# Query and key parts stored per sequence in DRAM, loaded as whole rows with the head dimension as the outermost index

## The edit

Both DRAM tensors get the sequence as an index ahead of the channel, so that a channel's row of one sequence is whole; the columns of Wq and Wk are put in the order (dimension, head) on the host, so that the 16 heads of one dimension lie side by side. A load takes one transfer for each query part, broadcast into its copies, and one for the key parts that go with it. The stores are cut in two, one for each chunk of 128 channels. The three rows of maxima go in one transfer.

```diff
-                        sp.dma_start(dram["k_parts"][part].rearrange("(c p) s -> p c s", p=P)[:, :, some],
-                                     k_parts[:, part, :, some]).then_inc(s["stored"], 16)
+                        for c in range(CC):
+                            sp.dma_start(dram["k_parts"][part, seqs, c * P:(c + 1) * P, :].rearrange("b p s -> p b s"),
+                                         k_parts[:, part, c, some].rearrange("p (b s) -> p b s", s=S2)).then_inc(s["stored"], 16)
...
-LOADED = 16 * (2 * len(TERMS) + 1)
+LOADED = 16 * (2 * PARTS + 1)
...
-    for r, (of_q, of_k) in enumerate(TERMS):
-        rows = slice(r * HD, (r + 1) * HD)
-        sp.dma_start(q_pack[rows, :, :], dram["q_parts"][of_q].rearrange("(h d) t -> d h t", d=HD)
-                     [:, :, bass.ds(b * T, T)]).then_inc(came, 16)
-        sp.dma_start(k_pack[rows, :, :], dram["k_parts"][of_k].rearrange("(h d) s -> d h s", d=HD)
-                     [:, :, bass.ds(b * S2, S2)]).then_inc(came, 16)
+    first = 0
+    for part in range(PARTS):
+        copies = PARTS - part
+        rows = slice(first * HD, (first + copies) * HD)
+        sp.dma_start(q_pack[rows, :, :], dram["q_parts"][part, b].rearrange("(d o h) t -> d o (h t)", o=1, d=HD)
+                     .to_broadcast([HD, copies, H * T])).then_inc(came, 16)
+        sp.dma_start(k_pack[rows, :, :], dram["k_parts"][0:copies, b].rearrange("r (d h) s -> d r (h s)", d=HD)).then_inc(came, 16)
+        first += copies
...
-                        sp.dma_start(dram["q_parts"][part].rearrange("(c p) t -> p c t", p=P)[:, :, bass.ds(g * GN, GN)],
-                                     q_parts[i][:, part]).then_inc(s[f"out{i}"], 16)
+                        for c in range(CC):
+                            sp.dma_start(dram["q_parts"][part, g * GB:(g + 1) * GB, c * P:(c + 1) * P, :].rearrange("b p t -> p b t"),
+                                         q_parts[i][:, part, c, :].rearrange("p (b t) -> p b t", b=GB)).then_inc(s[f"out{i}"], 16)
...
-                    for part in range(PARTS):
-                        sp.dma_start(q_pack[b % SLOTTED][Q_ROWS + part:Q_ROWS + part + 1, :, :],
-                                     top_t[part * H:(part + 1) * H, :]).then_inc(s["top_in"], 16)
+                    sp.dma_start(q_pack[b % SLOTTED][Q_ROWS:Q_ROWS + PARTS, :, :], top_t[:]).then_inc(s["top_in"], 16)
...
-    dram["q_parts"] = nc.dram_tensor("q_parts", [PARTS, C, N], BF16, kind="Internal").ap()
-    dram["k_parts"] = nc.dram_tensor("k_parts", [PARTS, C, B * S2], BF16, kind="Internal").ap()
+    dram["q_parts"] = nc.dram_tensor("q_parts", [PARTS, B, C, T], BF16, kind="Internal").ap()
+    dram["k_parts"] = nc.dram_tensor("k_parts", [PARTS, B, C, S2], BF16, kind="Internal").ap()
...
+    def by_dimension(w):
+        return np.ascontiguousarray(w.T.reshape(C, H, HD).transpose(0, 2, 1).reshape(C, C))
...
-        "Wq": np.ascontiguousarray(a["L0_xattn_Wq"].T),
-        "xWk": np.ascontiguousarray(a["L0_xattn_Wk"].T),
+        "Wq": by_dimension(a["L0_xattn_Wq"]),
+        "xWk": by_dimension(a["L0_xattn_Wk"]),
```

More of the change, by code:

```diff
@@ L241, in _ @@
                         sp.wait_ge(s[ready], done)
-                        sp.dma_start(dram["k_parts"][part].rearrange("(c p) s -> p c s", p=P)[:, :, some],
-                                     k_parts[:, part, :, some]).then_inc(s["stored"], 16)
+                        for c in range(CC):
+                            sp.dma_start(dram["k_parts"][part, seqs, c * P:(c + 1) * P, :].rearrange("b p s -> p b s"),
+                                         k_parts[:, part, c, some].rearrange("p (b s) -> p b s", s=S2)).then_inc(s["stored"], 16)
                 sp.wait_ge(s["w_o1_in"], 16)
-                sp.wait_ge(s["stored"], 16 * (1 + STORES * (1 + PARTS)))
+                sp.wait_ge(s["stored"], 16 * (1 + STORES * (1 + PARTS * CC)))
             @block.gpsimd
@@ L970, in _ @@
                     if g == 1:
-                        sp.wait_ge(s["out0"], 16 * PARTS)
+                        sp.wait_ge(s["out0"], 16 * PARTS * CC)
                         sp.wait_ge(s["ones"], 2 * SLOTTED)
@@ L976, in _ @@
                     if g == 3:
-                        sp.wait_ge(s["out1"], 16 * PARTS)
+                        sp.wait_ge(s["out1"], 16 * PARTS * CC)
                         load_rows(sp, dram, q_pack[2], k_pack[2], 2, s["rows_in"])
@@ L980, in _ @@
                         load_rows(sp, dram, q_pack[3], k_pack[3], 3, s["rows_in"])
-                sp.wait_ge(s["out0"], 16 * PARTS * G // 2)
+                sp.wait_ge(s["out0"], 16 * PARTS * CC * G // 2)
                 sp.wait_ge(s["rows_in"], LOADED_BEFORE * LOADED)
                 sp.wait_ge(s["attention_in"], 2 * 16)
-                sp.wait_ge(s["out1"], 16 * PARTS * G // 2)
+                sp.wait_ge(s["out1"], 16 * PARTS * CC * G // 2)
             def wait_stored(eng, g, i):
                 if not isinstance(g, int) or g >= 2:
-                    eng.wait_ge(s[f"out{i}"], (g - i) * (16 * PARTS // 2))
+                    eng.wait_ge(s[f"out{i}"], (g - i) * (16 * PARTS * CC // 2))
             @block.gpsimd
@@ L1273, in rows_of_maxima @@
                     wait(dve, s["top_tr"], b)
-                    wait(dve, s["top_in"], b, 16 * PARTS, 16 * PARTS - 1, back=1)
+                    wait(dve, s["top_in"], b, 16, 15, back=1)
                     dve.tensor_copy(top_t[:], top_bank[0:PARTS * H, 0:T]).then_inc(s["top_t"], 1)
@@ L1344, in logits @@
                     if p == 0:
-                        wait(pe, s["top_in"], b, 16 * PARTS, 16 * PARTS - 1)
+                        wait(pe, s["top_in"], b, 16, 15)
                     if p < 2:
```

## The program it belongs to

```python
# src = ctx_1024 (16, 120, 256), tgt = layernorm(x) (16, 256, 256), H = HD = 16
q = (tgt @ Wq.T).reshape(b, t, H, HD).transpose(0, 2, 1, 3)
k = (src @ Wk.T).reshape(b, s, H, HD).transpose(0, 2, 1, 3)
v = (src @ Wv.T).reshape(b, s, H, HD).transpose(0, 2, 1, 3)
scores = jnp.einsum('bhtd,bhsd->bhts', q, k) / np.sqrt(HD)
scores = jnp.where(mask, scores, -jnp.inf)
attn = jax.nn.softmax(scores, axis=-1)
out = jnp.einsum('bhts,bhsd->bhtd', attn, v)
out = out.transpose(0, 2, 1, 3).reshape(b, t, d) @ Wo.T
```

## Baseline

| | before |
|---|---|
| time, median of 3 runs (range) | 975.72 us (973.95 to 976.16) |
| the profiled execution's own time | 976.13 us |
| its span | 974.3 us |
| TensorE busy | 787.0 us (81%) |
| VectorE busy | 694.0 us (71%) |
| ScalarE busy | 551.3 us (57%) |
| DMA packets, of those under 512 B | 79,689, 30,379 |

### Profiler output for the unedited kernel

How to read it: one execution, slowest core, us unless ns; L and a number is a source line. 1 busy time by engine, 2 the same in 40 slices (tenths; PEclk the granted TensorE clock), 3 DMA queues, 4 the chain that set the end, 5 groups by cost and what they waited for, 6 DMA issues and landing times. The chain is left out here.

```text
span 974.3 us, 14880 instructions
## 1 busy us (share of the span) xinstructions
PE 787.0 (81%) x5200; PEld 600.7 (62%) x5200; DVE 694.0 (71%) x1112; ACT 551.3 (57%) x867; POOL 128.5 (13%) x100
## 2 busy tenths in 40 slices
PE   4745999999739999999995673499988984985898
PEld 3634888888528778888884331266666642442897
DVE  1372899989686768676754872677888846995797
ACT  1445999986545555445543452155555553775994
POOL 1000000000022201222205950000000002330000
PEclk9976999999869999999997787599999996997899
DMA  9520000000020000000005399859999500000012
GB/s 249 171 72 31 0 1 1 1 1 1 0 97 2 1 0 0 0 0 0 0 1 145 99 139 167 139 52 109 118 118 107 46 2 6 1 0 1 22 65 87
DMA packets 79689, 49.89 MB, mean 51 GB/s; under 512 B 30379, under 2 KB 79019, under 8 KB 79275
## 3 DMA queue, kind: packets, MB, share of 16 engines
q1 hardware_dynamic: 79635, 49.19, 32.3%
HBM read 33.37 MB, written 15.40 MB: 50 GB/s over the span
## 5 line engine op out<-in xcount | busy, mean ns | idle before, releaser
L865 PE MATMUL c_ps_h<-c_xk,c_wk 128*128 128x512 f32 x384 | 97.7, 404 | 19.0 <-DVE c_xk L804 9.6
L1255 DVE TENSOR_REDUCE a_top<-a_ps_s 128x4 f32<-128x480 f32 x128 | 78.5, 651 | 28.4 <-PE a_ps_s L1337 27.0
L865 PEld LDWEIGHTS c_ps_h<-c_xk,c_wk 128*128 128x128 f32 x384 | 69.8, 191 | 44.6 <-DVE c_square L830 20.5
L1236 ACT ACTIVATE a_probs<-a_ps_p 120x512 f32<-120x512 f32 x128 | 70.1, 590 | 42.7 <-PE a_ps_p L1351 42.5
L873 PE MATMUL c_ps_o<-c_wv,c_squares 128*128 128x256 f32 x768 | 94.2, 284 | 0.0
L873 PEld LDWEIGHTS c_ps_o<-c_wv,c_squares 128*128 128x128 f32 x768 | 92.7, 192 | 0.1
L1337 PE MATMUL a_ps_s<-k_pack,q_pack 97*128 97x120 bf16 x512 | 52.7, 232 | 33.0 <-PEq L953 19.2
L1683 PE MATMUL o_ps<-w_out,o_hi 128*128 128x256 f32 x256 | 62.9, 287 | 16.3 <-DVE o_lo L1651 16.2
L757 ACT ACTIVATE c_square<-c_ps_h 128x512 f32<-128x512 f32 x64 | 38.3, 598 | 60.9 <-PE c_ps_h L865 58.1
L1337 PEld LDWEIGHTS a_ps_s<-k_pack,q_pack 97*128 97x128 bf16 x512 | 35.9, 104 | 55.7 <-issue 30.5
L1683 PE MATMUL o_ps<-w_out,o_lo 128*128 128x256 f32 x256 | 61.8, 283 | 0.0
(11 more groups left out here) (261 smaller groups left out, 1806.9 us busy)
## 6 DMA issues: line engine op xcount, KB each, us to landing
q_pack<-q_parts SPq DMA_DIRECT2D x96, 128.0 KB, 6.4
q_parts<-p_q_parts SPq DMA_DIRECT2D x24, 256.0 KB, 6.8
k_pack<-k_parts SPq DMA_DIRECT2D x96, 60.0 KB, 6.6
xs<-in_x SPq DMA_DIRECT2D x4, 1024.0 KB, 12.9
out<-xs SPq DMA_DIRECT2D x16, 256.0 KB, 2.2
k_parts<-s_k_parts SPq DMA_DIRECT2D x6, 480.0 KB, 7.3
s_ctx<-in_ctx SPq DMA_DIRECT2D x2, 960.0 KB, 9.9
context_values<-s_values SPq DMA_DIRECT2D x2, 960.0 KB, 6.2
```

The lines of the kernel that those rows point to most:

```text
L865: last = pe.matmul(ps_h[h % 2][:], w_k[w_part][:, k, h * P:(h + 1) * P], k_parts[x_part][:, k, :], start=(n == 0 and k == 0), stop=(n == l ...
L1236: act.activation(probs[:, p, :], ps_p[p % 2][0:S2, :], ACT.Exp, scale=HD ** -0.5).then_inc(s["probs"], 1)
L1255: dve.tensor_reduce(top[:, tile, quad * 4:quad * 4 + 4], ps_s[n % 2][:, 0:4 * S2].rearrange("p (h s) -> p h s", h=4), AX.X, ALU.max, negat ...
```

## Timing with the edit

The kernel now needs 1.0% less time.

The changed kernel takes 966.99 us (median of 4 runs, 962.51 to 967.62) against 975.94 us of the kernel before in the same comparison (4 runs, 973.95 to 979.32): a ratio of 0.9895, 95% interval 0.9854 to 0.9936, so about 9 us faster. The profiled execution took 967.2 us, its span is 965.4 us.

A forecast was written before the change was run, and what follows sets the result against it. The prediction took the DMA queues to bound the projection pass. It summed +10.5 us (preparation), -6 (projection) and -2 (attention) to +2.5 us, so 978 us, slightly slower, range 963 to 994 us.

The forecast's parts named there:

- the other way: Large pieces near memory's rate, small stores no slower per byte: projection waits 24 to 8 us, preparation costs 6; 964 us.
- the projection term: Projection pass: a load falls from 9 to 4 us, a store rises from 3.2 to 4.6; 6 us saved.
- The preparation term: End of preparation: 6,144 key-store pieces take 15 to 18 us, not 4.5, ending 9 to 12 us later; +10.5 us.
- The attention term: Start of attention: the first wait for the rows of maxima, 1.6 us, goes and its load lands sooner; -2 us.

## Looking back

### Why the prediction was wrong

The prediction summed +10.5 us in the preparation, -6 us in the projection pass and -2 us at the start of the attention to 978 us, slightly slower, and named 964 us as the other way. The kernel took 966.99 us, inside the range of 963 to 994 us, but about 9 us faster where 2.5 us slower was forecast. The traces of before and after say +4.6, -11.2 and -1.1 us. The two large terms were each off by 5 to 6 us in the same direction.

**The main cause of the gain** is that fewer issues stand ahead of a store in the projection pass, which took 96.6 us before and 85.3 us after. There SyncE issues the stores of each step and the load of a sequence's rows in one order, and ScalarE cannot write a tile of query parts again before its store of two steps earlier has landed. With whole rows but still thirteen transfers a load, the pass took 93.1 us; with the copies of each query part, and the key parts that go with it, joined into one transfer each, seven a load, 85.3 us; with three (a kernel that leaves out the second and third parts), 80.0 us. ScalarE's waits for the stores fell in step: 24.0 us before, then 20.1, 13.4 and 8.1. So 7.7 of the 11.2 us came from fewer issues ahead of a store.

The other 3.5 us came with whole rows at the old count, and their cause stays open. In the kernel before the 16 engines were full throughout the cycles, at a plateau near 105 GB/s, and the issues of a load stood 0.8 us apart there, against 0.49 us in the two loads before, the second of them with full engines too (572 to 578 us). But full engines are not needed for a pass as long: with small pieces for the keys only it took 97.1 us while the engines had holes, and with thirteen transfers of spaced small pieces 96.7 us, where each issue was longer even on idle engines (0.6 us). In every new kernel SyncE issued almost without a gap in the cycles measured; whether small pieces cost through the engines or through SyncE's issue is not told apart.

On this the Trainium skill, in Perfetto Trace Analysis, section What "DMA-bound" means, says that a stage can also be bound by the sequencer of the issuing engine, seen as a track full of DMA issues. The trace agrees: with whole rows in thirteen transfers SyncE issued one load transfer every 0.46 us and the next store began within 0.1 us of the last of them, while the engines' row had holes.

**The step that failed in the projection term** was to count only pieces on the engines ("about 40 us, 6 us saved"). It had the fall from 13 transfers to 7 in its text but gave it no price. The price was to be read in the timeline before, where a load's thirteen issues fill the 10.7 us between two stores (start us, us):

```profile
579.47 1.61 SPq L963 DMA_DIRECT2D q_parts<-p_q_parts  x3
581.12 0.63 SPq L912 DMA_DIRECT2D q_pack<-q_parts  x1
581.80 1.11 SPq L914 DMA_DIRECT2D k_pack<-k_parts  x1
...
591.86 2.06 SPq L963 DMA_DIRECT2D q_parts<-p_q_parts  x3
```

What the runs showed in its place: six transfers fewer at the same pieces are worth 7.7 us. The term also charged the stores for their smaller pieces, 3.2 to 4.6 us a store. On the engines that did not happen: stores peaked at 343 GB/s in 512 B pieces and at 379 GB/s in 1 KB pieces. What the halving cost was SyncE's time, 3.3 us for a store's six issues where three took 1.6 and 2.1. A load's 2,976 pieces were miscounted, 3,072 by the trace; this moves the 48 ns a piece to 47 and nothing else.

**The preparation term** had the right mechanism and the wrong size. The stores of the keys in pieces of 240 B do end the pass now: the time mix starts 5.2 us after VectorE's last step, 0.7 us before, and 0.7 us again when the keys are stored as before. But it was priced at 40 to 48 ns a piece and engine, taken from loads. The DMA view of the changed kernel from 70 to 80 us has 6,006 packets under 512 B, all but some hundred of them pieces of 240 B, which is 27 ns a piece on one of 16 engines (10 us x 16 / 5,900), and 142 GB/s for these pieces:

```profile
DMA  9979947999999999999999999999999999999987
GB/s 315 249 152 189 195 83 160 227 226 233 216 179 135 191 191 188 184 190 154 156 156 146 171 160 134 150 169 121 115 156 174 176 157 138 146 113 146 93 85 66
DMA packets 6034, 1.65 MB, mean 165 GB/s; under 512 B 6006, under 2 KB 6006, under 8 KB 6006
```

So 6,144 pieces took about 10 us, not 15 to 18, and the pass ended at 82.1 us, not at 86 to 89. The Trainium skill, DMA: Bandwidth & Descriptors, section Specifications, gives 512 B as the least size for full rate. The rates agree for both kinds of piece, 142 GB/s for stores of 240 B and near 340 for stores of 512 B.

**The attention term**, 2 us from joining the transfers of the row maxima, came out as 1.1 us, with the wait of 1.6 us for the first of them gone. That the joining did it is not shown: two kernels that had it too, but small pieces in their loads, still waited 0.8 and 0.5 us and took 186.8 and 186.5 us for the pass, as before (186.5).

**The other way, 964 us** (waits in the projection pass cut from 24 to 8 us, 6 us for the preparation), came near partly by luck: it took 16 us from the projection pass and 6 us for the preparation, where 11.2 and 4.6 were measured, so its two misses partly offset each other. Its reason, large pieces near the memory's rate, is only half borne out: large pieces alone left the pass at 93.1 us.

### What to carry to other kernels

Where one queue issues loads and stores in order, price a load twice: by its pieces on the engines, and by its number of issues ahead of the next store that someone waits for. A full row of engines does not yet say which of the two holds a stage: change the count and the pieces apart, and look whether the issue itself changed with them. A layout that makes rows whole may earn more by letting several transfers become one (7.7 us here) than by the size of its pieces (3.5 us for whole rows, with the longer issue of the halved stores already paid). Price stores by rows of stores, not of loads.

### What the runs showed of the hardware

- Small pieces cost more on the way in than on the way out in these transfers. Loads of 512 and 240 B (376 B a piece on average: 1,128 KB in 3,072) held a plateau near 108 GB/s, about 56 ns a piece and engine (376 x 16 / 108); stores of 240 B took about 27 ns, and stores of 512 B near their peak about 24 ns (512 x 16 / 340). A load's transfer writes 16 rows of its tile and a store reads 128; whether that or the direction matters was not taken apart.
- An issue on SyncE was not constant: in a run of transfers 0.46 us apart with thirteen whole rows, 0.59 us with seven joined ones, 0.6 us with whole query rows and small key pieces, and 0.65 us with thirteen spaced small ones, there also on idle engines. In the kernel before it was 0.49 us in the first two loads of the projection pass and about 0.8 in the next two, with the same transfers. What it depends on was not taken apart.
- The preparation pass, apart from its stores, wanders by several us from one profiled execution to the next: VectorE's last step began at 72.8 us in two kernels where the clock granted to TensorE from 50 to 60 us was 1.00, and at 79.0 and 78.7 us in two where it was 0.66. That the clock is the cause was not tested. Differences of passes say more than differences of single executions here.
